# Six of the sixteen states of a selective scan summed by ScalarE and GpSimd, in place of four

## The edit

Two more states, 6 and 13, are summed by ScalarE and GpSimd, in the seven units in which states are shared. The functions that count the sums take their counts from the same list.

```
-SHARED = (1, 4, 8, 11)
+SHARED = (1, 4, 6, 8, 11, 13)
 T_RING = 3
```

## The computation

```
dA  = exp(einsum('bld,dn->lbdn', delta, A))            # 16 states n, 512 channels d
dBu = einsum('bld,bln,bld->lbdn', delta, Bp, u)
def step(state, inp):
    a, b, c = inp
    state = a * state + b
    y = einsum('bdn,bn->bd', state, c)                 # the sum over the states
    return state, y
_, ys = scan(step, x0, (dA, dBu, C_t))
y = (ys + u * D) * silu(z);  x = layernorm(x + y @ out_proj_w.T)
x = layernorm(x + relu(x @ w1 + b1) @ w2 + b2)
```

## The kernel as it stood

| | before |
|---|---|
| time, median of 3 | 1253.57 us |
| the profiled execution's time | 1255.7 us |
| its span | 1253.9 us |
| VectorE (DVE) busy | 1175.1 us, 94% of the span |
| GpSimd (POOL) busy | 874.4 us, 70% |
| ScalarE (ACT) busy | 721.9 us, 58% |
| TensorE (PE) busy | 972.5 us, 78% |
| mean granted TensorE clock | 0.882 of full speed |

### Its profile

The page is one execution under the profiler, slowest core; times in us unless marked ns, Lnnn a source line. Parts: engine busy times, 40 slices in busy tenths (PEclk is TensorE's granted clock), DMA queues, the critical chain, the costliest instruction groups (busy, mean ns, idle before and its releaser), DMA issues.

```text
span 1253.9 us, 15210 instructions
## 1 busy us (share of the span) xinstructions
PE 972.5 (78%) x4512; PEld 698.2 (56%) x4512; DVE 1175.1 (94%) x1527; ACT 721.9 (58%) x1269; POOL 874.4 (70%) x695
## 2 busy tenths in 40 slices
PE   6468666797878878797778878688777977877887
PEld 2334454466645656465654666455554656656665
DVE  3899999999999999999999999999999999999971
ACT  4655735566557664567555665566645675454532
POOL 1478886877778696787967877786867879665520
PEclk9776678887989898898998979899998989979989
DMA  5111111111111110112101121111101112111000
GB/s 169 39 49 45 50 34 36 33 44 59 34 51 44 34 51 34 51 44 60 34 25 51 44 59 34 51 36 43 51 26 35 51 35 59 34 51 32 28 10 17
DMA packets 40485, 55.43 MB, mean 44 GB/s; under 512 B 5186, under 2 KB 23107, under 8 KB 40404
## 3 DMA queue, kind: packets, MB, share of 16 engines
q1 hardware_dynamic: 40404, 54.46, 14.6%
HBM read 49.99 MB, written 4.46 MB: 43 GB/s over the span
## 4 chain that ended last, share of the span: by engine, by line
DVE 44%; PE 24%; issue 18%; POOL 11%; ACT 1%; DVEq 1%; DMA 0%; SPq 0%; POOLq 0%; ACTq 0%
DVE h L675 16%; DVE acc L622 11%; PE po L773 11%; POOL dbu L428 8%; PE hT L790 7%; PE pp L773 6%; DVE h L666 4%; DVE cv L704 3%; POOL acc L436 3%; DVE sp_w L725 2%; DVE delta L737 1%; DVE zg L748 1%; DVE stats L628 1%; DVE stats L629 1%; DVE state L684 1%
## 5 line engine op out<-in xcount | busy, mean ns | idle before, releaser
L428 POOL TENSOR_TENSOR dbu<-du,bbc 128x512 f32<-128x512 f32 x448 | 580.2, 1309 | 211.9 <-DVE h L675 176.7
L790 PE MATMUL hT<-ident,h 128*128 128x128 f32 x2048 | 341.3, 300 | 212.7 <-DVE acc L622 158.2
L489 ACT ACTIVATE dA<-delta,A 128x512 f32<-128x512 f32 x448 | 308.3, 690 | 330.6 <-DVE h L675 329.7
L790 PEld LDWEIGHTS hT<-ident,h 128*128 128x128 f32 x2048 | 255.2, 154 | 324.4 <-DVE h L675 205.2
L675 DVE TENSOR_TENSOR_SCAN h<-dA,dbu 128x512 f32<-128x512 f32 x256 | 307.1, 1207 | 0.7 <-ACT dA L489 0.7
L622 DVE SCALAR_TENSOR_TENSOR acc<-hT,ct,acc 128x512 f32<-128x512 f32 x400 | 290.4, 726 | 14.7 <-PE hT L790 14.4
L675 DVE TENSOR_TENSOR_SCAN h<-dA,state,dbu 128x512 f32<-128x512 f32 x192 | 241.6, 1269 | 0.0
L436 POOL TENSOR_TENSOR acc<-acc,prod 128x512 f32<-128x512 f32 x112 | 164.1, 1465 | 0.0
L773 PE MATMUL po<-x1T,w 128*128 128x256 f32 x448 | 121.8, 421 | 1.5 <-ACT x1T L591 1.4
L423 POOL TENSOR_TENSOR dbu<-du,bbc 128x512 f32<-128x512 f32 x64 | 81.0, 1275 | 41.4 <-DVE h L666 41.2
L773 PE MATMUL po<-w,hid 128*128 128x256 f32 x448 | 109.1, 387 | 0.1
(11 more groups left out here) (130 smaller groups left out, 1129.5 us busy)
## 6 DMA issues: line engine op xcount, KB each, us to landing
bbc<-b_rows SPq DMA_DIRECT2D x128, 256.0 KB, 3.2
xT<-in_xT SPq DMA_DIRECT2D x8, 512.0 KB, 3.8
xTz<-in_xT SPq DMA_DIRECT2D x16, 256.0 KB, 3.6
xrT<-in_xT SPq DMA_DIRECT2D x16, 256.0 KB, 4.3
out<-y SPq DMA_DIRECT2D x16, 256.0 KB, 2.2
w<-in_w SPq DMA_DIRECT2D x2, 1024.0 KB
winT<-in_winT SPq DMA_DIRECT2D x2, 512.0 KB, 4.9
woT<-in_woT SPq DMA_DIRECT2D x1, 512.0 KB
```

The lines of the kernel that those rows point to most:

```text
L428: nc.gpsimd.tensor_tensor(dbu[:, i % DB_RING, :], du[:, s % 2, k, :], bbc[:, t % B_RING, :], ALU.mult).then_inc(s_db, 1)
L489: nc.scalar.activation(dA[i % 2][:, :], delta[:, s % 2, k, :], ACT.Exp, scale=A[:, k, n:n + 1]).then_inc(s_da, 1)
L790: last = nc.tensor.transpose(hT[t % 2][:, c * P:(c + 1) * P], h[:, (NS * g + m) % H_RING, c, t * P:(t + 1) * P], ident[:])
```

## Timing with the edit

Slower: a run takes 2.7% more time than it did.

The changed kernel takes 1287.08 us (median of 4 runs, 1284.52 to 1295.08) against 1253.99 us in the runs beside it: a ratio of 1.0272, interval 1.0225 to 1.0319. That is 33.1 us more, where 1247 us were forecast. The profiled execution of the changed kernel was the slowest of its four (1295.08 us, span 1293.3 us), so its rows add up to 39.4 us more span than before.

What follows compares the result with a forecast made beforehand. VectorE was taken to bound the kernel (98.4% busy): of at most 36 us from skipped sums, waits left about 1 us a unit, 7 us in all, giving 1247 us, range 1235 to 1259.

Steps and rivals of the forecast that it cites:

- The sums taken from VectorE: On VectorE, 56 additions fewer, each worth 0.63 us between scans: 36 us together, the most the change can give (1218 us).
- late in two stretches: GpSimd's dbu come late after state 6's additions (waits some 1 us) and around state 13's (about 3 us a unit).
- A gain of 7 us: Net over seven units: about 1.5 us a unit gained at state 6, 0.5 us a unit lost at state 13.
- the price of the SBUF-only instructions: Busier GpSimd lengthens VectorE's operations from SBUF to SBUF; not in the 1247 us, named only towards about 1259 us.
- its other side: Strongest way to a slower result: longer SBUF-to-SBUF operations on VectorE, state 13 costing 2 us more a unit; about 1259 us.
- A gain of 1.5 us a unit: In state 6's stretch VectorE skips 2.5 us of sums, then waits some 1 us for dbu, and for a dA.

## Review

### Why the prediction was wrong

The main cause of the 33.1 us: additions on GpSimd close the pauses in its work, and VectorE's instructions that work from SBUF to SBUF, where they fall beside its dense work, wait, some of them until GpSimd's run of instructions ends. With the two groups that had grown most given an operand in PSUM (sp_w, a subtraction in the preparation of the next unit, and the copies of the state), the kernels with six and with four shared states took 1244.20 and 1240.98 us: 3.2 us apart and no longer 33.1, so 29.9 us went with these two groups.

- **The sums taken from VectorE were priced at 36 us.** This held roughly: their busy time fell by 39.3 us (290.4 to 251.1), part of which had overlapped its neighbours; with the two groups that grew out of the way, VectorE's whole busy time fell by 27.7 us.
- **GpSimd was forecast to be late in two stretches, some 4 us a unit in seven units, about 28 us in all.** The mechanism was right: with state 13 alone added the scans wait for dbu, with state 6 alone added they wait for dA behind ScalarE's work (10.0 us, against 0.7 us before). With the operand in PSUM in both kernels, the scans with six shared states were idle 33.3 us before they start, those with four not at all. A gain of 7 us was forecast from this balance; measured, with that edit, the kernel is 3.2 us slower. That is some 10 us of the 40 us between forecast and result; the other 30 belong to the next step.
- **The step that failed is the price of the SBUF-only instructions.** The sum that gave 1247 us put it at nothing. The prediction had it only as its other side, "the busier GpSimd lengthens VectorE's operations from SBUF to SBUF", at 2 us a unit ("about 1259 us"; seven units make it 1261), read from the convolution's sums (1168 ns in the mean, 751 ns in the first unit). Those did not change at all: 73.6 us and 1168 ns before and after. The cost fell on instructions that had looked cheap: sp_w went from 27.9 to 52.3 us, since the unit's first one now stood beside GpSimd's run of dbu after state 6's additions (4.28 us for 0.67 us of work); the state copies went from 19.5 to 36.7 us. 41.6 us together is more than the sums gave. The forecast went by a mean where the position decides: whether an instruction meets a full stretch of GpSimd or a pause.
- **What speaks against a mere delay of GpSimd.** Holding GpSimd up by one wait until the unit's first sp_w was done brought the changed kernel from 1287.08 to 1270.38 us, and sp_w to 31.0 us. If VectorE had only been waiting for GpSimd's results, a further delay of GpSimd would not have helped. And with the operand in PSUM the scans' waits grew only from 26.5 to 33.3 us.
- **Each state loses alone:** state 6 added to the four takes 1272.01 us, state 13 added 1265.97 us. A gain of 1.5 us a unit was forecast for state 6; it lost 17.5 us in seven units, and sp_w grew by 19.4 us there.

The Trainium skill's page "SBUF — State Buffer", section "Who interferes with whom", says that a VectorE instruction with two SBUF inputs contends with a GpSimd instruction that reads SBUF, that copies can contend as well, and that an instruction with at most one SBUF input outside the 2-port modes does not. The traces agree: sp_w (two SBUF inputs) went from 871 to 1633 ns and the copy from 305 to 574 ns in the mean, and with one operand in PSUM they took 675 and 152 ns beside the same GpSimd work. The Trainium skill's page "Perfetto Trace Analysis", section "Optimizing Scalar/DVE Operations", warns that moving operations between VectorE and GpSimd might not help since they share a read port of SBUF; here the move made the kernel 33.1 us slower.

What stays open: the 41.6 us were taken out for both groups together, and for sp_w alone by the held-up GpSimd (16.7 us). The copies were not tried alone, and with the operand in PSUM they also stood at another place, so their share rests on the traces. The 41.6 us come from the slowest execution of the changed kernel; one copy in it took 4.9 us more than the same copy in later units (6.05 and 1.18 us).

### What to carry to other kernels

Before work is moved from VectorE to GpSimd, list VectorE's instructions whose operands all lie in SBUF, and look where in time they stand against GpSimd's pauses: a GpSimd that is 73% busy can still make one of them last 4 us where its work is dense, and everything behind it waits as well. An operand in PSUM took such instructions out of the way (13 us in the kernel before, 43 us in the changed one, by a trial edit that changed sp_w's numbers and so is no remedy as it stands), and where that is not possible, a deliberate pause of GpSimd at the right step can be cheaper than the wait (9.9 us of pauses in seven units made the kernel 16.7 us faster). A mean duration of a group does not tell this price; the longest ones and what stood beside them do.

### What was not expected of the hardware

The wait of VectorE did not always end with the GpSimd instruction that ran when it began. In the changed kernel sp_w at 574.93 stood through three dbu (3.74 us), and the copy at 655.81 to the end of a run of eight. The longest was a copy of 6.05 us, through a du and four dbu; it ended at 191.92 us, the last dbu at 191.90. The copies at the same place two and four units later took 1.18 us each. VectorE's row and GpSimd's:

```profile
185.87 6.05 DVE L684 COPY state<-h 128x4 f32<-128x4 f32 x1
```

```profile
185.76 1.26 POOL L441 TENSOR_TENSOR du<-delta,u 128x512 f32<-128x512 f32 x1
186.98 4.92 POOL L428 TENSOR_TENSOR dbu<-du,bbc 128x512 f32<-128x512 f32 x4
```

Elsewhere a copy got through after one instruction; the timelines of VectorE and GpSimd there:

```profile
719.95 1.11 DVE L684 COPY state<-h 128x4 f32<-128x4 f32 x1
```

```profile
719.76 1.27 POOL L436 TENSOR_TENSOR acc<-acc,prod 128x512 f32<-128x512 f32 x1
720.98 1.27 POOL L428 TENSOR_TENSOR dbu<-du,bbc 128x512 f32<-128x512 f32 x1
```

This copy ended at 721.06, just after the addition's end at 721.03, although a dbu followed at once. What decides whether VectorE gets in between two GpSimd instructions was not tried.
